# First hidden product of the first layer: three bfloat16 parts stacked on the contraction rows instead of one float32 product

### What is the reference?

```python
def _L0_gnn_ref(node_input, node_attr, edge_attr, edge_scalar_attr, Wsc0, Wsc1, Wl1_0, Wl1_1, Wfc1, Wfc2, Wfc3, Wl2_s, Wl2_v, Wa, edge_src, edge_dst):
    a = node_attr[:, 0]
    xs = node_input[:, :64]
    xv = node_input[:, 64:].reshape(N, 32, 3)
    sc_s, sc_v = _fctp_scalar_attr(xs, xv, Wsc0, Wsc1, a)
    f_s, f_v = _fctp_scalar_attr(xs, xv, Wl1_0, Wl1_1, a)
    h = jax.nn.gelu(edge_scalar_attr @ Wfc1 / np.sqrt(8.0))
    h = jax.nn.gelu(h @ Wfc2 / np.sqrt(64.0))
    w = h @ Wfc3 / np.sqrt(64.0)
    w0, w1, w2, w3 = (w[:, :64], w[:, 64:128], w[:, 128:160], w[:, 160:192])
    gs = f_s[edge_src]
    gv = f_v[edge_src]
    y0 = edge_attr[:, 0]
    y1 = edge_attr[:, 1:4]
    mid0 = w0 * gs * y0[:, None]
    mid1 = w3 * jnp.einsum('euc,ec->eu', gv, y1) * INV_SQRT3
    mid2 = (w1 * gs)[:, :, None] * y1[:, None, :]
    mid3 = w2[:, :, None] * gv * y0[:, None, None]
    ...
    ns0, ns1, nv2, nv3 = (seg(mid0), seg(mid1), seg(mid2), seg(mid3))
    ...
# x: (12500, 160); src, dst: 200000 edges, sorted by dst; edge_attr_8: (200000, 8)
x = _layernorm(x + _L0_gnn_ref(x, node_vec1, edge_attr_4, edge_attr_8, ..., src, dst), axis=-1)
x = _layernorm(x + _L1_gnn_ref(x, node_vec1, src, dst, edge_attr_4, edge_attr_16, ...), axis=-1)
return x
```

### What does the change do?

The edge attributes and the weights of the first hidden product of the first layer are each split into three bfloat16 parts (high, middle, low), whose sum is the float32 number. Eight of the pairings of parts are stacked on the 128 contraction rows, 16 rows each: parts 0, 1, 2 of the attributes against part 0 of the weights, 0, 1, 2 against part 1, and 0, 1 against part 2. One bfloat16 product over 128 rows and 512 columns then stands for the float32 one over 32 rows. The attributes are split in the first stage: 14 pieces of 896 columns are loaded, split by four VectorE operations each, and stored as three tensors (`parts`); in the first layer three DMAs per group load them, where one loaded the float32 attributes. The second layer's product now takes all 128 rows, still in float32.

```diff
--- before.py
+++ after.py
@@ -24,6 +24,7 @@
 from concourse import mybir
 
 F32 = mybir.dt.float32
+BF16 = mybir.dt.bfloat16
 I32 = mybir.dt.int32
 ALU = mybir.AluOpType
 ACT = mybir.ActivationFunctionType
@@ -48,6 +49,7 @@
 CHUNKS = NT // CH
 QUAD = 4
 QUADS = -(-CH // QUAD)
+PIECE = GROUPS * GROUP * 8 // P // CHUNKS
 W_PARTS = (0, 0, 0, 1, 1, 1, 2, 2)
 HELPED = 4
 ROWS = P * NT + P
@@ -55,7 +57,6 @@
 ZW = D + 1
 NI = 3 * TILES + 1
 NB = 5
-EA_ROWS = 32
 EPS = 1e-5
 PREP = 6
 DOTS = 3
@@ -91,7 +92,7 @@
     def __init__(self, n, ea, attrs):
         self.n, self.ea, self.attrs = n, ea, attrs
         self.deep = n == 0
-        self.ea_counts = 16
+        self.ea_counts = 48 if n == 0 else 16
         self.func = ACT.Gelu_apprx_tanh if n == 0 else ACT.Silu
 
         self.scale = MS ** -0.5 * 96 ** -0.5 * (32 ** -0.5 if n == 0 else 10 ** -0.5 * COS)
@@ -228,6 +229,9 @@
     f_dram = [nc.dram_tensor(f"f{l}", (P * NT, D), F32).ap() for l in range(2)]
     acc_dram = [nc.dram_tensor(f"acc{l}", (ROWS, ZW), F32).ap() for l in range(2)]
 
+    parts_dram = nc.dram_tensor("parts", (3, GROUPS, 2 * layers[0].attrs, HID), BF16).ap()
+    parts_v = parts_dram.rearrange("a g r n -> a (g r n)").rearrange("a (p n) -> p a n", p=P)
+    ea8_v = dram["ea8"].rearrange("g r n -> (g r n)").rearrange("(p n) -> p n", p=P)
     x_in = dram["x"].rearrange("(p k) n -> p k n", k=NT)
     f0_v = f_dram[0].rearrange("(p k) n -> p k n", k=NT)
     base0_dram = nc.dram_tensor("base0", (P * NT, D), F32).ap()
@@ -265,6 +269,8 @@
         ints = sb("ints", [P, UNROLL, NI], I32)
         ysb = sb("ysb", [P, UNROLL, TILES, 4])
         ea = sb("ea", [P, UNROLL, HID])
+        ea_parts = sb("ea_parts", [P, UNROLL, HID], BF16)
+        wh1 = sb("wh1", [P, P], BF16)
         bases = sb("bases", [P, GROUPS + 1], I32)
         h1 = sb("h1", [P, HID])
         h2 = sb("h2", [P, 2, HID])
@@ -320,6 +326,14 @@
         def turned2(blk):
             return tail_t2[:, blk.slot - 1] if blk.slot else tT2[:, :]
 
+        piece_in = xn[:, :].rearrange("p a t n -> p (a t n)")[:, 0:2 * PIECE].rearrange("p (b n) -> p b n", b=2)
+        rest = prod[:, :].rearrange("p a h n -> p (a h n)")[:, 0:PIECE]
+        piece_parts = gath[:, :].rearrange("p a t n -> p (a t n)").bitcast(BF16)[:, 0:6 * PIECE].rearrange(
+            "p (b k n) -> p b k n", b=2, k=3)
+        w_parts = sb("w_parts", [P, 3, P], BF16)
+        w_rest = sb("w_rest", [P, 2, P])
+        w_sum = sb("w_sum", [P, 2, P], BF16)
+
         worst = sb("worst", [P, 15])
         ones = sb("ones", [P, 1])
         flag = sb("flag", [P, 1], I32)
@@ -329,7 +343,8 @@
 
         s = {n: sem(n) for n in (
             "consts_in", "bases_in", "attr_in", "memsets", "weights_in0", "weights_in1", "weights_scaled", "dst_in",
-            "span_step", "span_sum", "flag_set", "tick")}
+            "span_step", "span_sum", "flag_set", "tick", "w_split_step", "split_step", "split", "piece_in0", "piece_in1",
+            "parts_out0", "parts_out1")}
 
         n0 = {n: sem(f"n0_{n}") for n in (
             "in0", "in1", "turned_in0", "turned_in1", "psum", "made", "base", "out0", "out1")}
@@ -365,7 +380,13 @@
         def load_group(sp, L, at, b, loaded, ea_in):
             sp.dma_start(ints[:, b, :], dram["ints"][at].rearrange("a p n -> (a p) n")).then_inc(loaded, 16)
             sp.dma_start(ysb[:, b], dram["y"][at].rearrange("a p t c -> (a p) t c")).then_inc(loaded, 16)
-            sp.dma_start(ea[0:2 * L.attrs, b, :], L.ea[at].rearrange("a r n -> (a r) n")).then_inc(ea_in, 16)
+            if L.deep:
+                for lo, n in ((0, 3), (3, 3), (6, 2)):
+                    rows = slice(lo * 2 * L.attrs, (lo + n) * 2 * L.attrs)
+                    sp.dma_start(ea_parts[rows, b, :],
+                                 parts_dram[0:n, at].rearrange("a g r n -> a (g r) n")).then_inc(ea_in, 16)
+            else:
+                sp.dma_start(ea[0:2 * L.attrs, b, :], L.ea[at].rearrange("a r n -> (a r) n")).then_inc(ea_in, 16)
 
         def load_attr_b(sp):
             sp.dma_start(attr_b[:, :].rearrange("p (i j) -> p i j", j=PAIR),
@@ -472,11 +493,31 @@
                     sp.sem_inc(s["tick"], 1)
                 sp.dma_start(rows_in[:, b, :, 0:D], x_in[:, k, :]).then_inc(n0[f"in{b}"], 16)
 
+            def load_piece(i, b):
+                sp.dma_start(piece_in[:, b], ea8_v[:, bass.ds((i + b) * PIECE, PIECE)]).then_inc(s[f"piece_in{b}"], 16)
+
+            def store_parts(i, b):
+
+                sp.wait_ge(s["split"], i + (b + 1))
+                sp.sem_inc(s["tick"], 1)
+                sp.dma_start(parts_v[:, :, bass.ds((i + b) * PIECE, PIECE)],
+                             piece_parts[:, b]).then_inc(s[f"parts_out{b}"], 16)
             for c in range(4):
                 load0(c - c % 2, c % 2)
+                if c < 2:
+                    load_piece(0, c)
             with sp.Fori(2, CHUNKS // 2) as j:
                 for b in range(2):
                     load0(j * 2, b)
+                    store_parts(j * 2 - 4, b)
+                    load_piece(j * 2 - 2, b)
+            for c in range(CHUNKS - 4, CHUNKS):
+                store_parts(c - c % 2, c % 2)
+                if c < CHUNKS - 2:
+                    load_piece(c - c % 2 + 2, c % 2)
+
+            for b in range(2):
+                sp.wait_ge(s[f"parts_out{b}"], 16 * (CHUNKS // 2))
 
             sp.wait_ge(s["memsets"], 1)
             sp.wait_ge(s["flag_set"], 1)
@@ -790,7 +831,9 @@
             return mm(out[:, 0:2 * WN], h[:, q * P:(q + 1) * P], wt[L.n][:, W_W3:W_ZA1])
 
         def first_hidden(L, b):
-            return mm(hid_ps[:, :], wt[L.n][0:EA_ROWS, W_H1:W_H2], ea[0:EA_ROWS, b, :])
+            if L.deep:
+                return mm(hid_ps[:, :], wh1[:, :], ea_parts[:, b, :])
+            return mm(hid_ps[:, :], wt[L.n][:, W_H1:W_H2], ea[:, b, :])
 
         def block_turn(pe, blk):
             n, ps, rows = nb[0], bank[blk.banks[0]], mine(xn, blk)
@@ -1282,6 +1325,44 @@
             link(nc.vector.tensor_tensor(worst[:, 14:15], worst[:, 11:12], worst[:, 13:14], ALU.add))
             assert count[0] == SPAN_STEPS
 
+        def split_hidden_weights(dve):
+
+            count = [0]
+
+            def link(ins):
+                count[0] += 1
+                ins.then_inc(s["w_split_step"], 1)
+                dve.wait_ge(s["w_split_step"], count[0])
+            w = wt[0][:, W_H1:W_H2]
+            dve.wait_ge(s["consts_in"], 16)
+            link(nc.vector.tensor_copy(w_parts[:, 0, :], w))
+            link(nc.vector.tensor_tensor(w_rest[:, 0, :], w, w_parts[:, 0, :], ALU.subtract))
+            link(nc.vector.tensor_copy(w_parts[:, 1, :], w_rest[:, 0, :]))
+            link(nc.vector.tensor_tensor(w_parts[:, 2, :], w_rest[:, 0, :], w_parts[:, 1, :], ALU.subtract))
+            link(nc.vector.tensor_scalar(w_sum[:, 0, :], w_parts[:, 0, :], c_(C_MASK, 1), None, ALU.mult))
+            link(nc.vector.scalar_tensor_tensor(out=w_sum[:, 1, :], in0=w_parts[:, 1, :], scalar=c_(C_MASK + 1, 1),
+                                                in1=w_sum[:, 0, :], op0=ALU.mult, op1=ALU.add))
+            link(nc.vector.scalar_tensor_tensor(out=wh1[:, :], in0=w_parts[:, 2, :], scalar=c_(C_MASK + 2, 1),
+                                                in1=w_sum[:, 1, :], op0=ALU.mult, op1=ALU.add))
+
+        def split_piece(dve, i, b):
+
+            def own(k):
+
+                dve.wait_ge(s["split_step"], i * 3 + (b * 3 + k))
+            dve.wait_ge(s[f"piece_in{b}"], i * 8 + 16)
+            if reused(i):
+
+                dve.wait_ge(s[f"parts_out{b}"], i * 8)
+            x, (high, middle, low) = piece_in[:, b], (piece_parts[:, b, k] for k in range(3))
+            nc.vector.tensor_copy(high, x).then_inc(s["split_step"], 1)
+            own(1)
+            nc.vector.tensor_tensor(rest[:, :], x, high, ALU.subtract).then_inc(s["split_step"], 1)
+            own(2)
+            nc.vector.tensor_copy(middle, rest[:, :]).then_inc(s["split_step"], 1)
+            own(3)
+            nc.vector.tensor_tensor(low, rest[:, :], middle, ALU.subtract).then_inc(s["split"], 1)
+
         @block.vector
         def _(dve):
             for L in layers:
@@ -1296,6 +1377,7 @@
                     last = nc.vector.tensor_scalar(of_vx, of_vx, own_v * f, None, ALU.mult)
                 if L.n == 0:
                     last.then_inc(s["weights_scaled"], 1)
+                    split_hidden_weights(dve)
                 nc.vector.tensor_scalar(w[:, W_ZA1:W_ZB], w[:, W_ZA1:W_ZB], L.scale, None, ALU.mult)
                 nc.vector.tensor_scalar(w[0:DV, W_ZB:W_END], w[0:DV, W_ZB:W_END], L.scale, None, ALU.mult)
                 last = nc.vector.tensor_scalar(w[DV:P, W_ZB:W_END], w[DV:P, W_ZB:W_END], L.scale * 3 ** -0.5, None, ALU.mult)
@@ -1307,6 +1389,7 @@
             nc.vector.memset(ea[:, :, :], 0.0).then_inc(s["memsets"], 1)
             dve.wait_ge(s["consts_in"], 16)
             look_at_dst(dve)
```

(1 more changed line is left out.)

### What does the profiler show before the change?

One profiled execution on the slowest core, in us unless ns is written; L12 is line 12 of the kernel. 1 busy time (PEld: TensorE's weight loads), 2 busy tenths in 40 slices (PEclk: granted clock), 3 DMA queues, 4 the chain that ended last, 5 costly groups with the idle time before them and its releaser, 6 DMA issues.

```text
span 4185.5 us, 87280 instructions
## 1 busy us (share of the span) xinstructions
PE 3984.1 (95%) x21614; PEld 2963.5 (71%) x21614; DVE 2742.3 (66%) x9405; ACT 1677.5 (40%) x4599; POOL 3069.1 (73%) x3154
## 2 busy tenths in 40 slices
PE   7899999999999999999979998999999999999997
PEld 4677777777777777777756776777776677777766
DVE  2576767677676767767646666666666666666665
ACT  6244444444444444444423333333333333333333
POOL 2777777777777777777747777777777777777774
PEclk9899999999999999999979899989899988998998
DMA  8533333333333333333323333333333333333333
GB/s 260 155 92 93 88 94 89 91 90 91 93 87 93 90 90 89 91 93 88 92 61 88 89 91 88 92 91 87 92 88 91 90 91 90 87 91 88 92 88 69
DMA packets 409765, 396.94 MB, mean 95 GB/s; under 512 B 187184, under 2 KB 346032, under 8 KB 409712
## 3 DMA queue, kind: packets, MB, share of 16 engines
q0 software_dynamic: 150528, 257.10, 26.6%
q1 hardware_dynamic: 231584, 112.64, 10.8%
q10 hardware_dynamic: 27600, 26.60, 1.9%
HBM read 331.60 MB, written 64.43 MB: 95 GB/s over the span
## 4 chain that ended last, share of the span: by engine, by line
PE 52%; POOL 29%; issue 12%; DMA 3%; DVE 1%; ACT 1%; POOLq 0%; ACTq 0%; SPq 0%; DVEq 0%
PE bank L780 52%; POOL gath L490 29%; DMA gath<-f,ints 2%; DMA ysb<-in_y 1%; DVE prod L1003 0%; ACT two L758 0%; DMA f<-two 0%; PE bank L802 0%; PE bank L803 0%; DVE prod L1000 0%; DVE prod L1006 0%; DMA xT<-in_xT 0%; DVE stats L1041 0%; ACT two L757 0%; SPq L366 0%
## 5 line engine op out<-in xcount | busy, mean ns | idle before, releaser
L490 POOL DMA_INDIRECT gath<-f,ints x3136 | 3036.0, 968 | 1004.3 <-issue 972.0
L780 PEld LDWEIGHTS bank<-sel,prod 128*128 128x128 f32 x12544 | 1716.7, 200 | 645.0 <-DVE prod L1006 196.9
L780 PE MATMUL bank<-sel,prod 128*128 128x64 f32 x12544 | 1662.8, 278 | 133.9 <-DVE prod L1006 113.6
L780 PE MATMUL bank<-weights,h 128*128 128x384 f32 x3136 | 1414.2, 534 | 0.0
L1000 DVE TENSOR_TENSOR prod<-bank,gath 128x256 f32<-128x256 f32 x1568 | 663.9, 423 | 825.0 <-PE bank L780 791.9
L780 PEld LDWEIGHTS bank<-weights,h 128*128 128x128 f32 x3136 | 519.7, 198 | 362.7 <-issue 245.3
L987 DVE TENSOR_TENSOR gy<-gath,ysb 128x768 f32<-128x768 f32 x392 | 375.8, 959 | 413.3 <-DMA gath<-f,ints 412.5
L662 ACT ACTIVATE zsum<-bank 128x161 f32<-128x161 f32 x392 | 120.0, 306 | 1128.3 <-PE bank L780 1111.0
L1003 DVE TENSOR_TENSOR prod<-bank,gath 128x192 f32<-128x192 f32 x1568 | 545.1, 348 | 0.0
L574 ACT ACTIVATE h<-bank 128x512 f32<-128x512 f32 x588 | 351.2, 597 | 434.1 <-PE bank L780 425.5
L780 PE MATMUL bank<-ea,weights 32*128 32x512 f32 x784 | 453.1, 658 | 8.3 <-DMA ea<-in_ea 4.9
(11 more groups left out here) (76 smaller groups left out, 2534.0 us busy)
## 6 DMA issues: line engine op xcount, KB each, us to landing
gath<-f,ints POOLq DMA_INDIRECT x3136
acc<-zsum SPq DMA_DIRECT2D x392, 80.5 KB
rows_in<-acc SPq DMA_DIRECT2D x98, 161.0 KB, 2.9
ea<-in_ea SPq DMA_DIRECT2D x196, 64.0 KB
rows_in<-in_x SPq DMA_DIRECT2D x14, 560.0 KB, 4.6
f<-two ACTq DMA_DIRECT2D x14, 560.0 KB, 5.1
base<-base SPq DMA_DIRECT2D x14, 560.0 KB
xT<-base SPq DMA_DIRECT2D x49, 160.0 KB, 3.0
```

The source lines that it names most:

```text
L490: nc.gpsimd.indirect_dma_start(g_out, None, f_dram[l][:, :], bass.IndirectOffsetOnAxis(ap=idx, axis=0)).then_inc(done, 16)
L780: return nc.tensor.matmul(out, lhsT, rhs, start=start, stop=stop)
```

### How long did it take before?

| | before |
|---|---|
| median of 3 runs | 4195.82 us (4187.39 to 4201.71) |
| profiled execution, its own time | 4187.39 us |
| span of the profile | 4185.5 us |
| TensorE matmul busy | 3984.1 us (95%) |
| TensorE weight load busy | 2963.5 us (71%) |
| VectorE busy | 2742.3 us (66%) |
| ScalarE busy | 1677.5 us (40%) |
| GpSimd busy | 3069.1 us (73%) |
| first stage | first gather at 109.5 us |
| second layer's first gather | 2153.0 us |

### Did it help?

Change in run time: +0.86%.

The changed kernel is slower: 4232.65 us, median of 5 runs (4224.54 to 4237.73), against 4196.69 us for the kernel before (4187.39 to 4205.78, 5 runs). The ratio is 1.0086, 95% interval 1.0072 to 1.0099, about 36 us. The profiled execution after took 4237.63 us, the one before 4187.39 us, so the two traces lie 50 us apart, 14 us more than the medians.

A forecast was written before the change was run, and what follows sets the result against it. The prediction took GpSimd's gathers to set the pace of both layers. To 4196 us it added 32 for the longer start and took off 2 at the first layer's end: 4226 us, range 4198 to 4255.

The forecast's parts named there:

- The saving is worth about nothing (2 us): First layer: the matmul time saved lies off the gather chain; one shorter group at the layer's end gives 2 us at most.
- The rival: First layer: TensorE sets the pace, about 0.7 us a group comes back, 137 us, total 4090 us; chance of faster 0.08.
- the equal pace of the two layers: Gathers of both layers: one every 1.27 us, though the second has less matmul work, so gathers set the pace.
- The first stage costs 32 us: Start, before the first gather: added transfers and a SyncE wait make it longer, put at 32 us.
- transfers at 300 GB/s: First stage: 6.4 MB more read and 9.6 MB more written, 53 us, less what gaps and larger packets take up.
- SyncE first waits for the first split: First stage: SyncE waits for the first split, near 46 us, before it loads further chunks; no separate size given.
- The gathers keep their pace in the first layer: First layer: 0.95 us of work and a fixed 0.30 us gap, one gather every 1.27 us.
- the extra 96 KB a group: First layer's loads: the three parts raise the load by 96 KB a group, which a DMA share of 0.38 takes.
- The second layer is left alone: Second layer: the change leaves it alone, its gathers running at 1.27 us, 788 in 1000 us.

### Why was the prediction right, and which of its steps were not?

The prediction said 4226 us (range 4198 to 4255), slower: the gathers and not TensorE set the pace of both layers, so the saved matmul time is worth about 2 us, and the longer first stage costs 32. Measured were 4232.65 us, a ratio of 1.0086, about 36 us more. Side and size came out. But the prediction put both layers at no change, and neither held: by the ratios the first grew by about 19 us and the second shrank by about as much. That the total fits to 7 us is luck in so far as these two misses cancel.

**The main cause.** The change adds to a first stage that everything waits for, and what it saves is off the critical path. With the split alone put into the first stage, and the first layer left as it was, the first gather came at 139.2 us instead of 109.5. That kernel took 4206.6 us; it also holds the change's third part, the product over 128 rows in the second layer, which on its own takes the kernel from 4191.6 to 4171.9 us. So the first stage costs 30 us by the first gather and about 36 us by the ratios (1.0040 against 0.9954, whose intervals leave some 28 to 44 us).

**The saving is worth about nothing (2 us): right.** The kernel with the split and the new loads that still multiplies in float32 took 4222.1 us; with the quicker bfloat16 product it took 4232.7. With the bfloat16 product issued four times per group, 0.81 us more a group in the trace, the ratio to before was the same 1.0086 as with one. The rival, in which TensorE sets the first layer's pace and the kernel comes to 4090 us, is out. By the rows of that last kernel the bfloat16 product takes 0.27 us, against 1.12 us a group for the float32 one, so some 0.85 us a group were saved and bought nothing. The sign that gave it away before the change was the equal pace of the two layers, 1.27 us a gather, though the second has less matmul work. TensorE's 99.7% busy time in the first layer looked like a limit and was not one. The chain that ended last pointed the same wrong way: before the change it lay on TensorE for 52% of the span and on GpSimd for 29%, after it for 14% and 49%.

**The first stage costs 32 us: right in size, half wrong in its reason.** It was worked out from transfers at 300 GB/s, an estimate that no run bears out: the changed first stage moved 387 GB/s from 60 to 100 us. By the adds on GpSimd that end the chunks, its 28.8 us are three parts: a stop of about 7 us before the sixth chunk's loads, because SyncE first waits for the first split (this was named); a slower pace of the eight chunks behind it, 7.40 us each instead of 6.35, together 8.4 us; and a serial tail of 15.2 us after the last chunk, in which pieces are loaded, split and stored with nothing beside them (the first chunk was 1.6 us earlier). Whether the transfers or the waits set the slower pace was not taken apart. The tail was not foreseen. With 2 of 14 pieces left out of the split, the first gather came 8.9 us earlier, 8.5 of them behind the last chunk, where their share of the traffic would give 4.

**The gathers keep their pace in the first layer: wrong.** The prediction took 1.27 us as GpSimd's own fixed time, and let the extra 96 KB a group pass because the DMA share was only 0.38. The first layer's gathers took 2034.0 us instead of 1997.0 in the traces. A gather takes 0.95 us unless it starts while VectorE runs an operation with two SBUF inputs; then it waits for what is left of it, 0.64 us on average when the 0.96 us product of gathered rows and attributes began 0.1 to 0.3 us earlier, 0.23 us at 0.5 to 0.7, none when that product starts after the gather. From 300 to 1500 us, 1 of 942 gathers started 0.1 to 0.7 us after that product before the change, and 60 of 926 after it. Over the whole layer, gathers that start within the product carried 2.6 us beyond 0.945 us each before and 43.6 us after. Leaving that one product out of the changed kernel, with all its loads, brought the first layer's gathers to 2003.5 us and the ratio to 1.0059. The Trainium skill, SBUF — State Buffer, section "Who interferes with whom", says that a VectorE instruction with two SBUF inputs contends with a GpSimd instruction that reads SBUF, and that whoever comes first blocks the other for the whole instruction. The trace agrees where the product comes first: 95 gathers that started 0.1 to 0.7 us after it all ended 0.81 to 0.83 us after its end. Where the gather comes first the trace differs: a product that began 0.1 to 0.3 us after a gather took its usual 0.96 us, and one that began with it took at most 1.03, so there the measurement decides. The same section infers that descriptor generation is spared by `tensor_tensor`; here indirect gathers were held up by it, and the measurement decides.

How much of this comes from which part of the change is known only roughly. The three loads with the float32 product kept cost 14 us in the gathers and 15.5 us in the median over the split alone. The quicker product adds 23 us in the traces but only 3 us by the ratios (1.0086 against 1.0079, with intervals of 0.2%). The profiled execution of the changed kernel was 5 us slower than its median, that of the kernel with the loads 6 us faster, so the 23 us are too many. Why the loads, and then the quicker product, shift VectorE's phase against the gathers stays open. A lighter load on TensorE does not explain it alone: with the loads and the float32 product TensorE was 99.5% busy and the gathers within that product carried 22.2 us, and with the bfloat16 product issued four times still 41.5 us.

**The second layer is left alone: wrong.** The change lets its product take all 128 contraction rows instead of 32, with zeros in the rest. That one line in the kernel before made it faster by 0.46% (4171.9 against 4191.6 us). The granted clock of the second layer rose from 0.92 to 0.97 from 3100 to 4100 us, its 384-column matmuls went from 557 to 517 ns, and its gathers took 1980.7 us instead of 1992.8. The product itself took as long as before: 659 ns with 128 rows, 660 with 32. Why the clock is granted more often was not settled. That the gathers' stretch shrinks fits the overlap above: the stretch fell by 12.1 us, and gathers of this layer that started within that VectorE product carried 12.0 us beyond 0.945 us each before and 0.2 us with the 128 rows.

**The sum by the ratios.** First stage +36 us, the three loads +16, the product +3, the 128 rows -19: together +36. These are differences between neighbouring kernels, so they add up by construction, and each is known only to some 7 to 10 us. The prediction's 32 - 2 = 30 us had the first term nearly right, and the ones it left out come to zero between them.

### What carries over to other kernels?

Compare the pace of two stages with different work before believing a busy share: TensorE at 99.7% was not the limit, since the stage with less of its work ran no faster. When work is added to a stage that all engines wait for, count its serial end, and not only its bandwidth. Where GpSimd issues indirect gathers back to back, VectorE's operations on two SBUF inputs are part of its critical path, and a change elsewhere, here more loads and a quicker product, can move them onto the gathers.

### What did the runs show of the hardware that was not expected?

- A gather that starts within a VectorE operation on two SBUF inputs takes longer by about the rest of it: 1.65 us instead of 0.95 when the product of gathered rows and attributes (0.96 us) had started 0.13 us before. The edge is sharp: in the changed kernel the nine gathers that started up to 0.04 us after that product took 0.95 us, and the product 0.99 to 1.03; the five that started 0.06 to 0.10 us after it took 0.73 to 0.76 us more.
- With another GpSimd instruction VectorE is the one that waits. In the changed first stage eight of the 56 split operations took 2.7 to 3.3 us instead of 0.63 to 1.09, each beginning within an add on GpSimd (2.3 to 2.7 us, both inputs in SBUF); two of the eight were casts, with one input. The operation that should take 1.09 us ends 0.95 us after GpSimd's (timeline; one add of GpSimd, then the four operations of a piece):

```profile
...
71.53 2.55 POOL L577 TENSOR_TENSOR base<-two,rows_in 128x1120 f32 x1 [3.97 <-ACT two L799]
...
69.43 0.63 DVE L1358 CAST gath<-xn 128x896 bf16<-128x896 f32 x1 [4.05 <-DMA xn<-in_ea]
70.09 1.09 DVE L1360 TENSOR_TENSOR prod<-xn,gath 128x896 f32<-128x896 f32 x1
71.22 0.63 DVE L1362 CAST gath<-prod 128x896 bf16<-128x896 f32 x1
71.88 3.15 DVE L1364 TENSOR_TENSOR gath<-prod,gath 128x896 bf16<-128x896 f32 x1
...
```

- A float32 product over 128 contraction rows, three quarters of them zeros, took no longer than one over 32 (659 against 660 ns), and with it the granted clock was higher (0.969 against 0.945 over the whole kernel). Since the clock differs, equal cost at an equal clock is not shown.
- The DMA engines reached 392 GB/s on the first stage's traffic after the change (busy share 1.07), where they had moved 259 to 273 GB/s at a busy share of 0.92 to 0.95: the busy share was not a measure of what was left.
- The bfloat16 matmuls have no rows in the trace where one is issued a group, and rows for three where four are issued, so the busy time of TensorE is too low where they run.
